# Order of the lists between the feed-forward part and the expert units of a decoder layer

## What was changed

Nothing is added to or taken from what is computed; items move within the lists of the engines. GpSimd makes the scales of batch p before the value sum of q. VectorE, ScalarE and TensorE get new orders of shared pieces, turns, logits and reciprocals; the shared items inside `places` and `hots` move too. In `moe_phase`, the weight rows of units 0 to 3 are set before the token lists are built, the weight gathers of units 0 to 2 start as soon as the shared products are made (`s_hid_made`), and the fourth follows the lists, as its buffer lies over the one-hot matrices.

```diff
--- before.py
+++ after.py
...
             scales(p - 1, 1, ln2_stats, ln2_step)
             scales(q, 0, ln1_stats, ln1_step)
             value_sum(p)
+            scales(p, 1, ln2_stats, ln2_step)
             value_sum(q)
-            scales(p, 1, ln2_stats, ln2_step)
             scales(q, 1, ln2_stats, ln2_step)
 
         @block.scalar
...
             logit_exps(p - 1)
             s_first_half(1)
             s_gated(2)
-            x_columns(p)
             s_first_half(2)
             s_gated(3)
+            x_columns(p)
+            s_first_half(3)
+            s_gated(4)
             logit_exps(p)
-            s_first_half(3)
             x_columns(q)
             act.wait_ge(route, RS * q)
             logit_exps(q)
             for g in range(4, B):
-                s_gated(g)
                 s_first_half(g)
+                if g + 1 < B:
+                    s_gated(g + 1)
 
         @block.vector
         def _(dve):
...
             values(p)
             s_rest(dve, 0)
             key_sums(p)
+            shares(p)
             s_add(dve, 0)
-            shares(p)
             routed(p - 1)
             s_product(dve, 1)
             quotient(p)
...
             y_rows(p)
             values(q)
             y_stats(p)
-            s_add(dve, 1)
             s_product(dve, 2)
             key_sums(q)
             ln_rows(p, 1, ln2_step, rows2_made)
+            s_rest(dve, 2)
+            s_add(dve, 1)
             shares(q)
-            s_rest(dve, 2)
             xs_rest(p)
             quotient(q)
             s_add(dve, 2)
...
             routed(q)
             xs_rest(q)
             s_add(dve, 3)
+            s_product(dve, 4)
 
         @block.tensor
         def _(pe):
...
                 for s in range(QS):
                     slot(NQ - BB + hb, s, NB - 1, hb, hb == BB - 1 and s == QS - 1)
             p, q = B - 2, B - 1
+            s_first(0, 0)
+            s_first(0, 1)
             y_turn(p - 1)
-            s_first(0, 0)
             k_turn(p)
-            s_first(0, 1)
+            s_first(1, 0)
             x_turn(p - 1, p)
             k_turn(q)
-            s_first(1, 0)
             logits(p - 1)
             s_down(0)
             s_first(1, 1)
+            s_first(2, 0)
             y_turn(p)
-            s_first(2, 0)
             s_down(1)
             s_first(2, 1)
             s_first(3, 0)
             x_turn(p, None)
             s_down(2)
             s_first(3, 1)
+            s_first(4, 0)
             y_turn(q)
             logits(p)
             x_turn(q, None)
+            logits(q)
             s_down(3)
-            logits(q)
-            s_first(4, 0)
+            s_first(4, 1)
             ranks()
-            s_first(4, 1)
             for g in range(5, B):
                 s_first(g, 0)
                 s_down(g - 1)
                 s_first(g, 1)
             s_down(B - 1)
 
-    return Done(base, xps, rconsts, rones, const_set, routing_loaded, route, ranks_up, xn_stored, s_added,
+    return Done(base, xps, rconsts, rones, const_set, routing_loaded, route, ranks_up, xn_stored, s_hid_made, s_added,
                     s_product, s_rest, s_add)
...
                                             y[:, g.par, h, :], None, compute_op=ALU.add)\
                         .then_inc(y_stored[g.par], 16)
 
+            pool.wait_ge(done.s_hid_made, B).then_inc(pool_passed, 1)
+            for n in range(RING - 1):
+                fetch_w(Unit(0, n))
             pool.wait_ge(done.s_added, NT).then_inc(pool_passed, 1)
             pool.wait_ge(done.xn_stored, 16 * B).then_inc(pool_passed, 1)
             for n in range(2):
                 fetch_x(Unit(0, n))
-                fetch_w(Unit(0, n))
-            for n in range(2, 4):
-                fetch_w(Unit(0, n))
+            pool.wait_ge(list_made, 7).then_inc(pool_passed, 1)
+            fetch_w(Unit(0, RING - 1))
             for n in range(2, 4):
                 fetch_x(Unit(0, n))
             slots(pool, slot)
...
                     act.wait_ge(list_made, 7)
                 results(g)
 
-            x_first(Unit(0, 0))
             w1_first(Unit(0, 0))
             w2_first(Unit(0, 0))
             w1_first(Unit(0, 1))
+            x_first(Unit(0, 0))
             x_first(Unit(0, 1))
             gated(Unit(0, 0))
             hidden_first(Unit(0, 0))
...
                 dve.tensor_scalar(y_at[:, g.par, :], list_f[:, 1, bass.ds(UR * g.n, UR)], 1.0, None,
                                   ALU.mult).then_inc(y_at_set, 1)
 
-            def hots(q):
+            def hots(q, between=None):
 
                 par, k, t = q % 2, q * HT // NT, slice(q * HT % NT, q * HT % NT + HT)
                 if q > 1:
...
                    .then_inc(hot_made, 1)
                 dve.tensor_tensor(hot[:, par, :, :], each(column[:, k, t], P), across(columns, P), ALU.is_equal)\
                    .then_inc(hot_made, 1)
+                if between:
+                    between(dve, 7)
                 dve.wait_ge(hot_made, 4 * q + 1)
                 dve.tensor_tensor(ids, ws, each(token_no[:, t], LR), ALU.mult).then_inc(hot_made, 1)
                 dve.wait_ge(hot_made, 4 * q + 3)
...
                 dve.wait_ge(done.ranks_up, 1)
                 step(lambda: dve.tensor_scalar(flat(tot), xps[:, 1, 0:NE * NT], 1.0, None, ALU.mult))
                 step(lambda: dve.tensor_tensor_scan(flat(incl), same, flat(tot), 0.0, ALU.mult, ALU.add))
+                done.s_rest(dve, 4)
                 step(lambda: dve.tensor_tensor(flat(tot), flat(incl), flat(tot), ALU.subtract))
                 step(lambda: dve.tensor_tensor(flat(rank), xps[:, 0, 0:NE * NT], flat(tot), ALU.add))
                 step(lambda: dve.tensor_tensor(over[:, :, :], bcast(incl[:, :, NT - 1:NT], [P, NE, B]),
...
                                                bcast(first[:, :].rearrange("p (e o) -> p e o", o=1),
                                                      [P, NE, NT]), ALU.add))
 
-                done.s_product(dve, 4)
-
                 step(lambda: dve.tensor_scalar(turned[:, :, :], mask[:, :, :].rearrange("p e t -> p t e"),
                                                1.0, None, ALU.mult))
                 step(lambda: dve.tensor_tensor_scan(flat(nth), same, flat(turned), 0.0,
                                                     ALU.mult, ALU.add))
                 step(lambda: dve.tensor_tensor(flat(nth), flat(nth), flat(turned), ALU.mult))
-                done.s_rest(dve, 4)
+                done.s_add(dve, 4)
                 for src, dst in ((rank, place), (cw, wk)):
                     for k in range(TOPK):
                         step(lambda: dve.scalar_tensor_tensor(
                             out=pick[:, k, :, :], in0=nth[:, :, :], scalar=float(k + 1),
                             in1=src[:, :, :].rearrange("p e t -> p t e"), op0=ALU.is_equal, op1=ALU.mult))
+                    if dst is place:
+                        done.s_product(dve, 5)
                     step(lambda: dve.tensor_reduce(dst[:, :, :], pick[:, :, :, :], AX_X, ALU.add))
-                    done.s_add(dve, 4 if dst is place else 5)
-                    done.s_product(dve, 5 if dst is place else 6)
                     if dst is place:
+                        done.s_rest(dve, 5)
                         step(lambda: dve.tensor_scalar(placei[:, :, :], place[:, :, :], 1.0, None, ALU.mult))
                         step(lambda: dve.tensor_scalar(column_i[:, :, :], placei[:, :, :], P - 1, None,
                                                        ALU.bitwise_and))
                         step(lambda: dve.tensor_scalar(column[:, :, :], column_i[:, :, :], 1.0, None, ALU.mult))
                         step(lambda: dve.tensor_tensor(row_start[:, :, :], place[:, :, :], column[:, :, :],
                                                        ALU.subtract))
-                        done.s_rest(dve, 5)
+                done.s_add(dve, 5)
+                done.s_product(dve, 6)
 
                 step(lambda: dve.tensor_tensor(past[:, :, :],
                                                bcast(unit_no[:, :].rearrange("p (u o) -> p u o", o=1),
...
 
             dve.wait_ge(done.xn_stored, 16 * B)
             places()
+            for n in range(RING):
+                set_w_at(Unit(0, n))
             for q in range(HOTS):
-                hots(q)
+                hots(q, done.s_rest if q == 1 else None)
                 if q == 0:
                     done.s_add(dve, 6)
                     done.s_product(dve, 7)
-                if q == 1:
-                    done.s_rest(dve, 7)
                 if q == 2:
                     done.s_add(dve, 7)
+            w1_rest(Unit(0, 0))
             lists()
             for n in range(2):
                 set_x_at(Unit(0, n))
-                set_w_at(Unit(0, n))
-            for n in range(2, 4):
-                set_w_at(Unit(0, n))
-            x_rest(Unit(0, 0))
-            w1_rest(Unit(0, 0))
```

(5 more changed lines are left out.)

## The program it belongs to

```python
x = x + attn_ref(ln(x), ...)                # retention, then a GELU feed-forward part of width 2048
x = x + wkv(time_decay, time_first, k=ln(x), v=ctx)     # a recurrence over the 256 tokens
x = x + ffn_ref(ln(x), ...)

def ffn_ref(x, gate_w, bias, w_gate, w_up, w_down, sw_gate, sw_up, sw_down):
    scores = sigmoid(x @ gate_w.T)                       # 2048 tokens, 16 experts
    idx = top_k(scores + bias, 4)                        # weights: scores of the 4, over their sum
    routed = sum over experts of combine[:, e] * (silu(x @ wg.T) * (x @ wu.T)) @ wd.T
    shared = (silu(x @ sw_gate.T) * (x @ sw_up.T)) @ sw_down.T
    return routed + shared
```

## Baseline

| | before |
|---|---|
| median of three runs | 1494.19 us (1493.48 to 1494.67) |
| the profiled execution's own time | 1490.32 us |
| its span | 1488.4 us |
| busy over the span: TensorE, VectorE, ScalarE, GpSimd | 90%, 63%, 43%, 45% |
| 836 to 936 us: TensorE, VectorE busy; granted clock | 66.99, 79.11 us; 0.76 |
| 936 to 976 us | 31.77, 31.50 us; 0.96 |
| 976 to 1009 us | 24.11, 25.68 us; 0.95 |
| 1009 to 1035 us | 13.53, 9.82 us; 0.61 |
| 1035 to 1341 us | 305.66, 202.09 us; 1.00 |

### Profiler output for the unedited kernel

The page is one execution under the profiler, slowest core; times in us unless marked ns, Lnnn a source line. Parts: engine busy times, 40 slices in busy tenths (PEclk is TensorE's granted clock), DMA queues, the critical chain, the costliest instruction groups (busy, mean ns, idle before and its releaser), DMA issues.

```text
span 1488.4 us, 22611 instructions
## 1 busy us (share of the span) xinstructions
PE 1337.4 (90%) x8176; PEld 1165.8 (78%) x8176; DVE 942.4 (63%) x1402; ACT 645.4 (43%) x994; POOL 671.4 (45%) x483
## 2 busy tenths in 40 slices
PE   5999999998569999999999776866999999999994
PEld 4887888887458878877778665865999999999994
DVE  5455344453245648888988986874666666666762
ACT  4222221222065444564555331103666666566662
POOL 1333442232254434434433301003788877777873
PEclk9999999999679999999999877997999999999998
DMA  6000000000032323333323101205767697877784
GB/s 229 15 15 14 14 0 14 14 0 0 0 122 85 131 90 102 128 100 117 124 85 127 53 19 50 76 17 226 165 127 168 134 244 171 195 167 172 146 227 63
DMA packets 50251, 146.97 MB, mean 99 GB/s; under 512 B 10035, under 2 KB 10291, under 8 KB 46901
## 3 DMA queue, kind: packets, MB, share of 16 engines
q0 software_dynamic: 27824, 81.95, 23.9%
q1 hardware_dynamic: 22372, 64.30, 12.6%
HBM read 154.46 MB, written 33.03 MB: 126 GB/s over the span
## 4 chain that ended last, share of the span: by engine, by line
PE 39%; DVE 14%; DMA 9%; issue 6%; POOL 2%; ACT 1%; POOLq 0%; DVEq 0%; SPq 0%; ACTq 0%
PE m_g_ps L2213 10%; PE k_g_ps L1532 9%; PE k_d_ps L1544 8%; DMA out<-m_y_rows_sb,m_y_at_sb 7%; PE m_d_ps L2226 4%; DVE k_bb_sb L1225 3%; PE k_d_ps L1627 2%; PE turns_ps L2199 1%; PE k_g_ps L1612 1%; PE turns_ps L1554 1%; POOL m_x_rows_sb L1871 1%; DVE k_ek_sb L1255 1%; POOL out L1898 1%; ACT k_ek_sb L1074 1%; PE turns_ps L2242 1%
## 5 line engine op out<-in xcount | busy, mean ns | idle before, releaser
L2213 PE MATMUL m_g_ps<-m_xT_halves_sb,m_w_halves_sb 128*128 128x256 f32 x2256 | 284.2, 286 | 3.1 <-DVE m_w_halves_sb L1982 1.8
L2213 PEld LDWEIGHTS m_g_ps<-m_xT_halves_sb,m_w_halves_sb 128*128 128x128 f32 x2256 | 275.7, 193 | 4.2 <-issue 4.1
L1898 POOL DMA_INDIRECT out<-m_y_rows_sb,m_y_at_sb x94 | 178.7, 1902 | 65.9 <-issue 32.9
L1532 PE MATMUL k_g_ps<-k_cols_halves_sb,k_w_halves_sb 128*128 128x512 f32 x768 | 189.6, 404 | 7.9 <-DVE k_hidden_halves_sb L1371 6.5
L1544 PE MATMUL k_d_ps<-k_w_halves_sb,k_hidden_halves_sb 128*128 128x512 f32 x768 | 185.6, 395 | 0.0
L1532 PEld LDWEIGHTS k_g_ps<-k_cols_halves_sb,k_w_halves_sb 128*128 128x128 f32 x768 | 148.9, 196 | 41.6 <-issue 8.3
L1544 PEld LDWEIGHTS k_d_ps<-k_w_halves_sb,k_hidden_halves_sb 128*128 128x128 f32 x768 | 142.9, 189 | 31.6 <-issue 3.0
L1871 POOL DMA_INDIRECT m_x_rows_sb<-xn_rows,m_x_at_sb x94 | 105.6, 1123 | 131.5 <-DVE m_x_at_sb L2023 103.7
L967 POOL TENSOR_TENSOR k_w_halves_sb<-k_w_raw_sb,k_w_halves_sb 128x1024 fp32r<-128x1024 f32 x34 | 83.1, 2443 | 138.6 <-ACT k_w_halves_sb L1028 138.6
L532 PE MATMUL proj_ps<-attn_w_halves_sb,hT_halves_sb 128*128 128x512 f32 x576 | 142.9, 402 | 1.6 <-DVE hT_halves_sb L372 1.6
L2226 PE MATMUL m_d_ps<-m_w_halves_sb,m_hidden_halves_sb 128*128 128x512 f32 x564 | 136.8, 392 | 0.0
(11 more groups left out here) (262 smaller groups left out, 2371.1 us busy)
## 6 DMA issues: line engine op xcount, KB each, us to landing
k_w_raw_sb<-ffn_w SPq DMA_DIRECT2D x64, 512.0 KB, 3.6
xin_sb<-x SPq DMA_DIRECT2D x8, 512.0 KB, 3.4
k_x_sb<-x SPq DMA_DIRECT2D x8, 512.0 KB, 4.2
k_vT_sb<-ctx SPq DMA_DIRECT2D x8, 512.0 KB, 3.6
xn_rows<-k_xn_rows_of_batch_sb SPq DMA_DIRECT2D x8, 512.0 KB, 3.0
out<-acc SPq DMA_DIRECT2D x16, 256.0 KB, 2.1
scores_masked_sb_sb<-attn_w SPq DMA_DIRECT2D x3, 1024.0 KB, 6.0
qk_rows_sb<-attn_w SPq DMA_DIRECT2D x2, 1024.0 KB, 7.2
```

Of the source, the lines that this page charges most:

```text
L1532: last = pe.matmul(gps[:, c, :], w1(par, x, k, c), cols[:, y, k, bass.ds(j * TB, TB)], start=(m == 0 and k == 0), stop=(m == 2 and k == KC ...
L1898: pool.indirect_dma_start(out, bass.IndirectOffsetOnAxis(y_at[:, g.par, h:h + 1], 0), y[:, g.par, h, :], None, compute_op=ALU.add)\
L2213: last = pe.matmul(gps[:, g.par, part, c, :], w1h[:, g.par, i, w:w + P], xh[:, g.par, j, k, :], start=(m == 0 and k == 0), stop=(m == 2 an ...
```

## Expected

VectorE was taken to set the pace in the reordered stretch, and 47 units on TensorE the end. About 16 us before the lists plus 7 at the first unit, less one for new waits, gave 1472 us, range 1464 to 1483.

## Timing with the edit

New time over old: 0.9896, so faster.

| | before | after |
|---|---|---|
| median | 1493.84 us (1490.24 to 1494.67, 4 runs) | 1475.99 us (1474.54 to 1477.98, 4 runs) |
| ratio | | 0.9896 (95% interval 0.9864 to 0.9927) |
| span of the profiled execution | 1488.4 us | 1475.2 us |
| start of the reciprocal of batch 5 | 835.8 us | 844.6 us |
| from there to the first list instruction | 171.4 us | 155.9 us |

The kernel is 17.9 us faster by its medians. The reciprocal of batch 5 starts ahead of every changed list (the first moved item, on TensorE, follows it in the changed kernel), so its start serves as zero: from it on the changed kernel is 22.0 us shorter, 15.6 us of it before the token lists and 8.0 us at the first units. The spans differ by 13.2 us only, because this instruction, with nothing changed ahead of it, came 8.8 us later in the profile of the changed kernel; the experiments come back to that.

A forecast was written before the change was run, and what follows sets the result against it.

The forecast's parts named there:

- VectorE sets the pace and loses time where its list meets a slower neighbour: In the reordered stretch before the token lists, VectorE is busy most of the time, TensorE waits for it; no size given.
- The reciprocal of batch 6 ahead of the shared add: On VectorE before the token lists: the reciprocal no longer waits behind the first shared add, 2.6 us (waits 1.87 and 0.76).
- The layer norm's scales on GpSimd ahead of its value sum: Before the token lists: making the scales ahead of the value sum takes away most of a 3.28 us wait.
- The low half of the third shared piece: On VectorE ahead of a 6.5 us reciprocal: its down product goes early, about 10 us gained by the last normalised rows.
- The logits ahead of the fourth down product: On TensorE before the token lists: the new order shortens a 4.82 us wait, bringing the gain to 12 to 13 us.
- A shared remainder in the middle of the second one-hot group: Inside the token lists: running the last shared remainder there shrinks the 7.14 us wait by about 2 us.
- The sum of 16 us: Forecast total of the gains from the new orders before and inside the token lists, about 16 us.
- The first unit: Unit 0 no longer waits 7.67 us for weights; its first product stays slow at 8.33 us; saves 6 to 8 us.
- The way to slower: VectorE falls behind TensorE at three or four places, some 4 us each; output stores cancel the early start; 1499 us, chance 0.03.

## Review

### Why the prediction was right in its sum and where steps failed

The forecast was 1472 us from 1494, by 16 us before the token lists and 7 us at the first unit, less one. Measured were 1475.99 us beside 1493.84 us, and in a second comparison 1464.93 us beside 1490.26 us: 17.9 and 25.3 us less, one on either side of the forecast 22. The main cause is the new orders ahead of the token lists: with these orders alone the stretch from the reciprocal of batch 5, which starts ahead of every changed list, to the first instruction of the token lists took 156.3 us instead of 171.4 us, and the way on to unit 1 stayed as it was (27.5 us; 27.7 and 27.2 before). The early weight gathers, with the new list of the first units, are the second part: alone they left 171.5 us and took the way from the lists to unit 1 from 27.7 to 20.3 us. From that reciprocal to the end the two parts gave 15.5 and 8.0 us, the whole change 22.7 us (means of two profiles each, before 651.0 and after 628.3 us), so in the profiles they add, within the few us by which two profiles of one kernel differ.

The medians do not show that sum: on one chip the orders alone gave 11.8 us, the gathers alone 3.6 us and both together 25.3 us. Single executions of the kernel before went from 1484.05 to 1500.52 us there, and where the executions without a profile stood at the reciprocal was not seen, so this stays open.

- VectorE sets the pace and loses time where its list meets a slower neighbour: borne out. Its waits in the stretch fell from 32.7 to 13.3 us, it was busy 3.7 us longer, and the stretch became 15.6 us shorter.
- The reciprocal of batch 6 ahead of the shared add, 2.6 us: it starts 3.9 us earlier after the zero (30.2 instead of 34.1 us), by the waits of 2.63 us and the adds of about 1.3 us that stood ahead of it; the add itself only moves behind it. The quotient behind comes 2.7 us earlier, as forecast.
- The layer norm's scales on GpSimd ahead of its value sum, most of a wait of 3.28 us: this term was too large. The wait is gone, but the value sum now runs beside the rows of VectorE that use the scales, which took 2.85 us instead of 1.00 us, so 1.85 us went back and 1.43 us were left.
- The low half of the third shared piece (a remainder of 0.68 us) ahead of a reciprocal of 6.54 us, and about 10 us in all by the last normalised rows: they came 11.5 us earlier. With that one item put back behind the reciprocal they came 7.8 us later again, and the lists 6.5 to 8.1 us later. It is the larger of the two moves that were undone alone.
- The logits ahead of the fourth down product, 12 to 13 us in all: this step failed. By the last scores the changed kernel was 13.5 us ahead, and the wait for them fell from 4.82 to 2.83 us, but at the ranks, the next work on the way to the lists, it was 10.7 us ahead. With the logits put back behind the down product, in an otherwise changed kernel, the ranks came 0.7 us later and the lists after 155.7 us, against 155.9 and 154.3 us: no gain at the lists that can be told from the scatter. The down product stands ahead of the ranks on TensorE in both orders, so a wait of 1.82 us for the next shared product took the place of what was saved. The forecast counted one wait of VectorE and not TensorE's work behind it.
- A shared remainder in the middle of the second one-hot group, so that the 7.14 us wait there shrinks by about 2: the wait was 6.29 us in one profile of the changed kernel and 3.84 us in the other. The wait ends behind the last down product, which took 4.50 us before and 5.48 and 3.02 us after, at granted clocks of 0.63, 0.50 and 1.00. With that product's time taken off, 2.64 us are left before and 0.81 and 0.82 us after, 1.8 us less, as forecast. In the two profiles of the changed kernel the product met two clocks behind the same wait of 3.44 us, so that part is luck.
- The sum of 16 us: the terms named come to 14 to 15, so one or two us of it have no term. Measured were 15.6 and 17.1 us. The two terms that gave too little were covered by waits that the forecast does not name, those for shared first products between the ranks and the one-hot groups: 3.7 us before (1.18, 1.49 and 1.03 us) and 1.0 us after (0.21 and 0.79). That the total came out so close is in part luck. The weight remainder of 2.28 us that now fills the wait for the lists is no part of it: with the orders alone that wait stayed 2.91 us and the lists came after 156.3 us.
- The first unit, 6 to 8 us with its first product still at the slow level of the clock: 8.0 and 7.3 us in the two profiles of the changed kernel, 7.4 us with the gathers alone. The product started behind the token gather (3.66 us) and a turn, as forecast; it took 7.17 and 7.83 us, between 8.33 us before and 6.00 us for unit 1, so it was slow only in part.
- The way to slower, new waits of VectorE of some 4 us each and output stores that give the start back: one new wait came, the 1.82 us above, and the stores gave nothing back. From unit 1 to unit 46 the kernels took 421.3 to 424.2 us, with no difference between before (423.2, 421.6) and after (424.2, 421.3).

The changed stretch is 22.0 us shorter and the spans of the two profiles differ by 13.2 us; the 8.8 us in between lie ahead of every changed list and are not the change. The kernel before, profiled twice, reached its unchanged reciprocal at 835.8 and at 849.1 us, the changed kernel at 844.6 and 844.3 us. These two are no mark of the changed program, as the kernel with the gathers alone had 844.6 us too; the last section shows what all three had in common. Of the orders before the lists, only two were undone by themselves; how the rest divides among the others is read from the traces and not shown.

### What to carry to other kernels

When an engine goes through a fixed list, look for short items that another engine waits for and put them ahead of the long ones that nobody is waiting for yet: 0.68 us ahead of 6.54 us was worth 6 to 8 us here. Before counting a wait as gain, follow what the releasing engine must still do before the next common point; if all of it is needed there, the order is worth little (0.7 us at the ranks here, and nothing to be told apart at the lists). And take an instruction ahead of every edit as zero when two traces are compared: in two profiles of one kernel it came 13.3 us apart here.

### What the runs showed of the hardware

The early part of one program varies. Between 440 and 460 us the granted clock was 0.93 in the first profile of the kernel before and 0.73 in the second (windows: stretch, us, busy us of TensorE matmuls, its weight loads, VectorE, ScalarE and GpSimd, granted clock, DMA share, GB/s; first and second):

```profile
440.00:460.00 20.00, 20.00 (x82) 14.78 (x81) 8.11 (x10) 9.49 (x18) 6.59 (x8) 0.93 0.30 105
```

```profile
440.00:460.00 20.00, 17.30 (x54) 11.35 (x53) 12.11 (x9) 8.53 (x17) 9.63 (x9) 0.73 0.29 105
```

This is the handover from attention to the feed-forward part. In the 40 us ahead of it TensorE was busy 26.5 us in the first profile and 23.3 us in the second, and the full level came back later in the second: from 460 to 480 us the granted clock was 1.00 and 0.84. The second was also behind already: its second group of 24 feed-forward products began at 438.94 us, that of the first at 431.08 us.

About 4 us of that come from two VectorE instructions, which took 1.41 us in the first profile and 5.53 us in the second, with the same code. In the first, a GpSimd subtraction starts when the second of them is already under way; in the second, one starts ahead of both, and another follows it:

```profile
416.00 1.41 DVE L1355 SCALAR_TENSOR_TENSOR k_ev_sb<-acc,k_biased_sb,k_k_rows_sb 128x512 f32<-128x512 f32 x2 [1.47 <-POOL k_biased_sb L963]
417.02 2.61 POOL L967 TENSOR_TENSOR k_w_halves_sb<-k_w_raw_sb,k_w_halves_sb 128x1024 fp32r<-128x1024 f32 x1 [1.10 <-ACT k_w_halves_sb L1028]
```

```profile
420.16 2.35 POOL L967 TENSOR_TENSOR k_w_halves_sb<-k_w_raw_sb,k_w_halves_sb 128x1024 fp32r<-128x1024 f32 x1
420.27 5.53 DVE L1355 SCALAR_TENSOR_TENSOR k_ev_sb<-acc,k_biased_sb,k_k_rows_sb 128x512 f32<-128x512 f32 x2 [1.47 <-POOL k_biased_sb L963]
422.46 2.79 POOL L972 TENSOR_TENSOR k_w_halves_sb<-k_w_raw_sb,k_w_halves_sb 128x1024 fp32r<-128x1024 f32 x1
```

In the eight profiles of this case the pair took 1.4 us three times, and the reciprocal of batch 5 came at 835.8 to 840.9 us; 3.5 us three times (both profiles of the changed kernel and the one with the gathers alone), and it came at 844.3 to 844.6 us; and 5.5 us twice, and it came at 849.1 us and, where the granted clock from 440 to 460 us was 1.00, at 841.9 us. So the order in which two engines start near 419 us goes with where all that follows lies; no run changed this order alone.

The same holds VectorE up at another place. Two rows of VectorE (from SBUF to SBUF) took 2.85 us beside a GpSimd sum of 2.34 us, and 1.00 us without it:

```profile
899.40 2.85 DVE L1204 TENSOR_SCALAR k_xn_rows_of_batch_sb<-acc,k_mean_var_sb,k_rstd_sb 128x512 f32<-128x512 f32 x2
899.62 2.34 POOL L985 TENSOR_TENSOR k_ev_sb<-k_ev_sb,k_aa_sb 128x1024 f32<-128x1024 f32 x1 [1.93 <-DVE k_ek_last_sb L1244]
```

The Trainium skill, page "SBUF — State Buffer", section "SBUF: two separate sides", says that VectorE and GpSimd share a pair of ports under an exclusive lock: of a GpSimd instruction and a VectorE one that needs the pair (in a two-port mode, or with two SBUF inputs while GpSimd reads SBUF), the one that starts first has it for its whole length, and the other is blocked. The trace agrees: the second of the rows starts at 899.85 us, behind the start of the sum, and ends at 902.25 us, just behind the sum at 901.96 us; and the pair above, with two inputs in SBUF, ends at 425.80 us, just behind the second subtraction at 425.25 us. Which port mode the rows use, no run here shows.
